# One order of steps for even and one for odd slots on each engine, with the token shift ahead of the value spread

## The chip, the cores and the metric

The kernel runs on one core of a Trainium2 chip. The metric is the device time of one execution in microseconds (us). Engines are named as in the profile: PE is TensorE (PEld its weight loads), DVE is VectorE, ACT is ScalarE, POOL is GpSimd, and SP is the queue from which nearly all transfers are issued (SPq in the rows).

## The reference

A gated cross attention block and then a six-layer local-attention transformer run over 4 batches of 512 tokens with 128 channels, all in float32. Nearly all of the time is in the six layers. Each does this:

```python
for i in range(DEPTH):                                    # 6
    x = attn_layer(shift_tokens(x), Wqkv[i], q_scale[i], k_scale[i], Wo[i]) + x
    x = ffn_layer(shift_tokens(x), ln_g[i], ln_b[i], W1[i], b1[i], W2[i], b2[i]) + x

def attn_layer(x, Wqkv, qs, ksc, Wo):                     # 16 heads of 64 channels
    q, k, v = jnp.split(x @ Wqkv, 3, -1)
    q = l2norm(q) * qs;  k = l2norm(k) * ksc
    q = q * cos * scale + rotate_half(q) * sin * scale    # k with 1/scale
    out = local_attention(q, k, v)                        # windows of 32, each sees itself and the one before
    return out @ Wo
```

`shift_tokens` moves the upper 64 channels one token on. `ffn_layer` is a layer norm, two 128x341 projections, one of them through GELU, their product, and a projection back to 128 channels.

## The kernel before, in words

The layers run as 24 **turns**, one for each batch of each layer (`turns`, line 241), and three more to drain. A turn is 4 **blocks** u of 128 tokens, a block is 4 **slots** s, and two slots, an even and the odd one behind it, make a **duo**, since two groups of heads share the PSUM banks of one call of the score products. One slot projects one chunk of 512 columns of q or k. Work on a chunk or group is spread over later slots by fixed lags (line 62): rotation 1 slot later, norm scaling 3, turning on PE 4, keeping the turned chunk 5, scores and exponents 8, weighing 9, turning the probabilities 10, keeping them 11, weighted values 13. The feed-forward part of a turn runs one and two turns behind (`t1` and `t2` on DVE). Each engine has a function `slot` that issues its steps of one slot in a fixed order written out by hand. Engines are in order and meet only through semaphores. Below, **duo (u, s)** is the one whose even slot is s of block u, and line numbers are those of the profile.

**PE** (`slot`, line 1017). Even slot: the scores of two groups (L1029 a mask product, L1038), which wait until ACT has copied the last weighted values out of the same bank (L722); the chunk projection (L1121, three products, waits for the rotary sum of two chunks back); the value projection of half a block (L1121 again); the turning of one group of probabilities (L1091, waits for POOL's probabilities and until ACT has kept the turned ones before, L668); the feed-forward product of this slot; the turning of a rotated chunk (L1105). Odd slot: weighted values (L1066, wait until ACT has kept the values of this duo, L710), chunk projection, probabilities, feed-forward, chunk. The feed-forward products in even slots are one gate product in slots (0,0) and (0,2) and a linear one in (1,0) (L1182), the projection back in (2,0) (L1159), half of the output projection Wo in (2,2) (L1136), and the mean in (3,0) (L1142).

**ACT** (`slot`, line 656): in a slot the high half of the next block's tokens (L652, slot 0 only, waits for the shifted tokens), the copy of the turned probabilities (L668), GELU with a table load on either side in slot (0,3) (L673, L674), the copy of the turned chunk (L686, L690), four exponents (L698, wait for the row maximum), in even slots the value copy (L710) and the logarithm of the norms (L714), in odd ones the copy of the weighted values (L722), then squares of the chunk (L730), in even slots the seed of the inverse norms (L734), and in (3,0) and (3,1) the feed-forward norm (L739, L742, L744).

**DVE** (`slot`, line 836): the row maximum of the scores (L848), two sine products (L860), the norm sums of the chunk (L867), in even slots the floor of the norms (L874), the cosine product (L881), the rotary sum (L896), the inverse of the exponents' sums (L927, waits for this slot's exponents), and between these one or several of the 512-column feed-forward operations: L842 ahead of the maximum in (0,0); gate copies L950; hidden products L958; L891, L913 and L931 in (3,2); L918 in (3,3); L902 to L905, the input of the feed-forward part, behind the rotary sum in (2,3); the centring L909 behind the rotary sum in (3,0); the residual L942 in (2,0).

**POOL** (`slot`, line 552): probabilities (L563), four small steps of the inverse norms in odd slots, the low half of tokens (L525, odd slot s = 1) and weights (L515), the tables of the next turn, and the scaling of a chunk (L587).

**SP** (`turn`, line 437): in every even slot the value spread `spread_values`, which waits for the value copy of ACT and issues six transfers (L411) and two (L417). The weights of the next layer are loaded in (0,0) (L385). In (2,2), behind the spread, SP waits until all four blocks of shifted tokens have been read and issues the shift of the next turn's tokens, two transfers (L434, L435). Once per layer, from the second on, in the turn i = 1, thirteen transfers of feed-forward weights go out in (2,1), `load_ff` (L392 to L401).

Of the kernel before, what the change touches and what calls it, by code (L numbers as in the profile page):

```python
# [113 lines left out]
def build(nc, x, ctx_mem, mask, g_xattn, g_ffn, xb, wqkv, q_scale, k_scale, wo, ln_g, ln_b, w1, b1, w2, b2,  # L114
          consts, out):
    ctx = ExitStack()
    with ctx:
# [240 lines left out]
        def _(sp):  # L358
# [78 lines left out]
            def turn(layer, i, nominal):  # L437

                it = BATCHES * layer + i
                for u in range(BLOCKS):  # L440
                    for s in range(SLOTS):
                        if (u, s) == (0, 0) and nominal < TURNS - BATCHES:
                            load_pieces(layer + 1, 2 * i, PIECES + 2 * it)
                        ago, half = v_chunk(nominal, u, s)
                        if half is not None:
                            spread_values(BLOCKS * it + u - ago, half, (u - ago) % 2, nominal == 0 and u == ago)
                        if (u, s) == (2, 2) and nominal + 1 < TURNS:
                            sp.wait_ge(shifted_ready, BLOCKS * (it + 1))
                            shift_tokens((i + 1) % BATCHES)
# [26 lines left out]
        def _(pool):  # L476
# [75 lines left out]
            def slot(it, nominal, u, s):  # L552
                K = PER_TURN * it + SLOTS * u + s
                refined = s % 2 == 1 and in_body(nominal, u, s, SCALE)
                pair, n = 8 * it + 2 * u + (s - SCALE) // 2, (s - SCALE) // 2 % 2
                if refined:
                    refine(0, pair, n)
                if in_body(nominal, u, s, WEIGH):

# [6 lines left out]
                if refined:  # L566
                    refine(1, pair, n)
                if s == 1 and nominal * BLOCKS + u + 1 < TURNS * BLOCKS:
                    shift_low((u + 1) % BLOCKS, BLOCKS * it + u + 2)
                split = {(2, 1): 0, (2, 3): 1}.get((u, s))  # L570
                if split is not None and nominal < TURNS - BATCHES:
                    split_low(wqkv_piece(it, split), split, PIECES + 2 * it + split)
                if refined:
                    refine(2, pair, n)
                if s == 3 and u == 1 and nominal + 1 < TURNS:

                    pool.wait_ge(scales_in, 16 * 2)
                    pool.wait_ge(cos_ready, PER_TURN * it)
                    tables(it + 1)
                if refined:  # L580
                    refine(3, pair, n)
                if in_body(nominal, u, s, SCALE):

                    c, cs = K - SCALE, (s - SCALE) % SLOTS
                    pool.wait_ge(summed_ready, c + 1)
                    pool.wait_ge(inv_norm_ready, pair + 1)
# [4 lines left out]
                                       ALU.mult).then_inc(rotated_ready, 1)  # L591

# [3 lines left out]
        def _(act):  # L596
# [59 lines left out]
            def slot(it, nominal, u, s):  # L656
                K = PER_TURN * it + SLOTS * u + s
                pair, n = 8 * it + 2 * u + (s - 2) // 2, (s - 2) // 2 % 2
                if s == 0 and nominal * BLOCKS + u + 1 < TURNS * BLOCKS:

                    after(act, v_ready, 2 * (BLOCKS * it + u - 2))
                    shift_high(it if u < 3 else it + 1, (u + 1) % BLOCKS)
                if in_body(nominal, u, s, KEEP_P):

                    G = K - KEEP_P
                    act.wait_ge(pT_ready, G + 1)
                    after(act, o_ready, duos(it, u, s, KEEP_P) - 1)
                    act.copy(probs_T[:, (s - KEEP_P) % 4, :, :],  # L668
                             ps[:, PS_PT, 0:2 * P].rearrange("p (j q) -> p j q", j=2)).then_inc(pT_kept, 1)
                t = ff_turn(it, nominal, 2)  # L670
                if t is not None and (u, s) == (0, 3):
# [3 lines left out]
                if (u, s) == (2, 0) and nominal < TURNS - BATCHES:  # L675
                    split_next(0, it)
                if in_body(nominal, u, s, KEEP_QK):

# [46 lines left out]
                if (u, s) == (2, 2) and nominal < TURNS - BATCHES:  # L725
                    split_next(1, it)
# [498 lines left out]
```

## Time and profile before

| | |
|---|---|
| median of 3 runs | 1918.75 us (1914.7 to 1925.32) |
| the profiled execution | 1917.85 us |
| its span, first to last instruction | 1916.0 us |
| PE, DVE, ACT, POOL busy | 86%, 79%, 75%, 49% |
| mean granted TensorE clock | 0.969 of full |

How to read it: no engine is busy all the time, so the shares don't tell what bounds the kernel. The slots are the same in each turn, so one turn is read duo by duo: which wait ends last before the next duo's scores start.

### The profile page before, as it was taken

The numbers are of one execution on the slowest core, as the hardware profiler recorded it, in microseconds if no ns is written. First come the engines' busy times: TensorE is split into PE (matmuls) and PEld (weight loads), VectorE is DVE, ScalarE is ACT, GpSimd is POOL, SyncE is SP. The second block draws the span as 40 slices with busy tenths as digits, with TensorE's granted clock in tenths as the row PEclk, the third lists the DMA queues.
The fourth block names the chain that finished last, engine by engine and source line by source line (L and its number), as shares of the span: only waits on it lengthen the run. The fifth ranks groups of instructions, "written<-read, shape, count | busy, mean of one in ns | idle before, by whom it ended". The sixth has DMA issues, their size and how long they took to land.

```text
span 1916.0 us, 79494 instructions
## 1 busy us (share of the span) xinstructions
PE 1645.8 (86%) x30084; PEld 1133.8 (59%) x30084; DVE 1508.1 (79%) x3369; ACT 1436.5 (75%) x5312; POOL 940.2 (49%) x1837
## 2 busy tenths in 40 slices
PE   2579899899898898898998898998889989889976
PEld 1456666666566566566666565665666666566653
DVE  6688887887778778778778687787788788788763
ACT  3378877878778778679778687787687787687771
POOL 1166555555355456455555464554554554445430
PEclk9689999999899999999999999999999999999997
DMA  3012222222222222222222222222222222212110
GB/s 102 22 47 65 56 58 53 54 69 55 55 52 58 58 60 60 62 50 59 57 50 67 60 55 51 52 58 68 59 57 58 49 50 60 59 47 50 49 44 23
DMA packets 203419, 106.27 MB, mean 55 GB/s; under 512 B 33830, under 2 KB 200100, under 8 KB 203044
## 3 DMA queue, kind: packets, MB, share of 16 engines
q1 hardware_dynamic: 203044, 101.19, 21.1%
q8 instruction: 246, 4.03, 1.0%
q14 instruction: 129, 1.06, 0.2%
HBM read 18.38 MB, written 1.05 MB: 10 GB/s over the span
## 4 chain that ended last, share of the span: by engine, by line
PE 38%; DVE 22%; ACT 20%; issue 12%; SPq 6%; DMA 1%; POOL 1%; ACTq 0%; DVEq 0%; POOLq 0%
ACT exps L698 9%; PE ps L1121 8%; PE ps L1136 7%; PE ps L1038 6%; DVE sin_part L860 3%; PE ps L1066 3%; ACT attn_T L722 3%; PE ps L1159 3%; DVE neg_max L848 3%; PE ps L1105 3%; DVE ps L881 3%; PE ps L1029 2%; SPq L411 2%; DVE norm L867 2%; PE ps L1182 2%
## 5 line engine op out<-in xcount | busy, mean ns | idle before, releaser
L698 ACT ACTIVATE exps<-ps,neg_max 128x64 f32<-128x64 f32 x1536 | 464.3, 323 | 159.5 <-DVE neg_max L848 156.3
L563 POOL TENSOR_TENSOR probs<-exps,inv_sum 128x256 f32<-128x256 f32 x384 | 236.1, 615 | 369.1 <-DVE inv_sum L927 360.5
L587 POOL TENSOR_TENSOR rotated<-rotated,twice_inv_norm 128x512 f32<-128x512 f32 x384 | 400.4, 1043 | 28.6 <-POOL twice_inv_norm L549 1.3
L698 ACT ACTIVATION_READ_ACCUMULATOR exps<-ps,neg_max 128x1 f32 x1536 | 328.5, 214 | 0.0
L860 DVE TENSOR_TENSOR sin_part<-ps,rot 128x256 f32<-128x256 f32 x768 | 286.6, 415 | 10.2 <-ACT squares L730 10.2
L1121 PE MATMUL ps<-wqkv_high,shifted_low 128*128 128x512 f32 x576 | 270.5, 470 | 13.9 <-DVE rotated L896 8.0
L896 DVE TENSOR_TENSOR rotated<-ps,sin_part 128x512 f32<-128x512 f32 x384 | 264.9, 690 | 15.3 <-PE ps L1105 4.9
L1105 PEld LDWEIGHTS ps<-const,rotated 128*128 128x128 f32 x1536 | 188.0, 143 | 134.8 <-issue 123.3
L881 DVE TENSOR_TENSOR ps<-ps,rot 128x512 f32<-128x512 f32 x384 | 264.8, 690 | 0.5 <-issue 0.5
L867 DVE TENSOR_REDUCE norm<-squares 128x8 f32<-128x512 f32 x384 | 259.6, 676 | 0.0
L537 POOL TENSOR_TENSOR correction<-seed 128x16 f32<-128x16 f32 x192 | 41.3, 215 | 437.7 <-ACT seed L734 437.7
L1066 PE MATMUL ps<-q_buf,v_moved 64*64 64x32 f32 x9216 | 219.7, 222 | 35.2 <-issue 17.4
L848 DVE TENSOR_REDUCE neg_max<-ps 128x4 f32<-128x256 f32 x384 | 157.9, 411 | 115.3 <-PE ps L1038 113.8
L730 ACT ACTIVATE squares<-ps 128x512 f32<-128x512 f32 x384 | 242.1, 630 | 7.2 <-PE ps L1121 7.2
L1066 PEld LDWEIGHTS ps<-q_buf,v_moved 64*64 64x64 f32 x9216 | 201.1, 136 | 74.4 <-issue 73.9
L1105 PE MATMUL ps<-const,rotated 128*128 128x128 f32 x1536 | 234.8, 276 | 1.4 <-POOL rotated L587 1.3
L1121 PE MATMUL ps<-wqkv_high,shifted_high 128*128 128x512 f32 x576 | 231.4, 402 | 0.0
L1121 PE MATMUL ps<-wqkv_low,shifted_high 128*128 128x512 f32 x576 | 231.3, 402 | 0.0
L1136 PE MATMUL ps<-attn_T,wo_sb 128*128 128x512 f32 x384 | 175.2, 599 | 4.8 <-ACT attn_T L722 4.8
L1091 PE MATMUL ps<-const,probs 128*128 128x128 f32 x768 | 150.2, 278 | 31.2 <-ACT q_buf L668 30.3
L1182 PE MATMUL ps<-ff_in,w_sb 128*114 128x512 f32 (+1 forms) x288 | 151.4, 611 | 27.9 <-DVE gate_sb L958 24.7
L1038 PE MATMUL ps<-k_T,q_buf 64*32 64x64 f32 x12288 | 169.7, 224 | 0.0
(162 smaller groups left out, 3030.2 us busy)
## 6 DMA issues: line engine op xcount, KB each, us to landing
v_moved<-v_tokens SPq DMA_DIRECT2D x768, 64.0 KB, 2.1
v_moved<-v_tokens SPq DMA_DIRECT2D x764, 32.0 KB, 1.9
wqkv_raw<-in_L_ffn_Wqkv_dram SPq DMA_DIRECT2D x48, 192.0 KB, 3.0
wo_sb<-in_L_ffn_Wo_dram SPq DMA_DIRECT2D x6, 512.0 KB, 4.4
shifted<-stream SPq DMA_DIRECT2D x24, 128.0 KB, 2.4
shifted<-stream SPq DMA_DIRECT2D x24, 127.8 KB, 2.4
w_sb<-in_L_ffn_W_dram SPq DMA_DIRECT2D x6, 341.0 KB
out_dram<-x_tok SPq DMA_DIRECT2D x4, 256.0 KB, 2.5
```

Source lines behind the costliest of these rows:

```text
L587: pool.tensor_tensor(rotated[:, cs, :].rearrange("p (h d) -> p h d", h=8), rotated[:, cs, :].rearrange("p (h d) -> p h d", h=8), twice_inv ...
L698: last = act.activation(exps[:, s % 2, j, :], ps[:, scores_bank(s), j * KT:(j + 1) * KT], ACT.Exp, bias=neg_max[:, s % 2, j:j + 1], accum_ ...
L730: act.activation(squares[:, s % 2, :], ps[:, s % 2, :], ACT.Square).then_inc(squares_ready, 1)
L860: last = dve.tensor_tensor(swapped[:, :, h, :], halves[:, :, 1 - h, :], part.to_broadcast([P, 8, HALF]), ALU.mult)
L867: dve.tensor_reduce(norm2[:, cs, :, 0], squares[:, cs % 2, :].rearrange("p (h d) -> p h d", h=8), AX, ALU.add).then_inc(norm2_ready, 1)
L881: dve.tensor_tensor(bank.rearrange("p (h d) -> p h d", h=8), bank.rearrange("p (h d) -> p h d", h=8), rot_table(ct, 0 if cs < 2 else 2, cu ...
L896: dve.tensor_tensor(rotated[:, cs, :], bank, sin_part[:, cs % 2, :], ALU.add).then_inc(summed_ready, 1)
L1038: last = nc.tensor.matmul(ps[window * WINDOW:(window + 1) * WINDOW, scores_bank(side), j * KT:(j + 1) * KT], q_T[head, gu % 2, pair, WINDO ...
L1066: last = nc.tensor.matmul(ps[side * DHEAD:(side + 1) * DHEAD, PS_S if odd else PS_O, at:at + WINDOW], values, probs_T[keys, (s - VALUES + ...
L1105: last = nc.tensor.transpose(ps[:, PS_QKT, P * j:P * (j + 1)], rotated[:, s, P * j:P * (j + 1)], ident)
L1121: last = nc.tensor.matmul(out, x_part[:, u, tokens], w, start=(n == 0), stop=(n == 2))
L1136: last = nc.tensor.matmul(bank, wo_sb[:, j, :], attn_T[:, j, :], start=(j == 0), stop=(j == PAIRS - 1))
```

## The change

Each engine's `slot` is written as named steps and two orders of them, `even_slot` and `odd_slot`. The steps hold the same instructions with the same waits. On POOL and ACT the order that results is the old one. On SP, PE and DVE some steps change place. The new orders (SP's hunk in full; on PE and DVE the two lists, which replace the body of the old `slot`):

```diff
@@ sync: turn @@
+                        if (u, s) == (2, 2) and nominal + 1 < TURNS:
+                            sp.wait_ge(shifted_ready, BLOCKS * (it + 1))
+                            shift_tokens((i + 1) % BATCHES)
                         ago, half = v_chunk(nominal, u, s)
                         if half is not None:
                             spread_values(BLOCKS * it + u - ago, half, (u - ago) % 2, nominal == 0 and u == ago)
-                        if (u, s) == (2, 2) and nominal + 1 < TURNS:
-                            sp.wait_ge(shifted_ready, BLOCKS * (it + 1))
-                            shift_tokens((i + 1) % BATCHES)
@@ tensor @@
+            def even_slot(it, nominal, u, s, K):
+                scores(it, nominal, u, s, K)
+                project_values(it, nominal, u, s)
+                project_chunk(it, nominal, u, s, K)
+                feed_forward(it, nominal, u, s)
+                turn_probs(it, nominal, u, s, K)
+                turn_chunk(it, nominal, u, s, K)
+            def odd_slot(it, nominal, u, s, K):
+                weighted_values(it, nominal, u, s, K)
+                project_chunk(it, nominal, u, s, K)
+                turn_probs(it, nominal, u, s, K)
+                feed_forward(it, nominal, u, s)
...
+                turn_chunk(it, nominal, u, s, K)
@@ vector @@
+            def even_slot(it, nominal, u, s, K, t1, t2):
+                norm_sums(it, nominal, u, s, K)
+                if t2 is not None and (u, s) == (0, 0):
+                    normed_input(t2)
+                largest(it, nominal, u, s, K)
+                sine_products(it, nominal, u, s, K)
+                norm_floor(it, nominal, u, s, K)
+                cosine_product(it, nominal, u, s, K)
+                if t2 is not None and (u, s) == (0, 2):
+                    gate(t2, 2)
+                if t2 is not None and (u, s) == (0, 0):
+                    gate(t2, 0)
+                if t1 is not None and (u, s) == (3, 2):
+                    inverse_std(t1, 0)
+                if t1 is not None and (u, s) == (3, 0):
+                    centre(t1)
+                rotary_sum(it, nominal, u, s, K)
+                if t1 is not None and (u, s) == (3, 2):
+                    inverse_std(t1, 1)
+                inverse_sums(it, nominal, u, s, K)
+                if t1 is not None and (u, s) == (3, 2):
+                    inverse_std(t1, 2)
...
+                if t2 is not None and (u, s) == (2, 0):
+                    block_output(t2)
+            def odd_slot(it, nominal, u, s, K, t1, t2):
+                largest(it, nominal, u, s, K)
+                sine_products(it, nominal, u, s, K)
+                norm_sums(it, nominal, u, s, K)
+                cosine_product(it, nominal, u, s, K)
+                if t2 is not None and (u, s) == (0, 3):
+                    hidden(t2, 0)
+                if t2 is not None and (u, s) == (1, 3):
+                    hidden(t2, 2)
+                if t1 is not None and (u, s) == (3, 3):
+                    scaled_input(t1)
+                if t2 is not None and (u, s) == (0, 3):
+                    hidden(t2, 1)
+                inverse_sums(it, nominal, u, s, K)
+                if t2 is not None and (u, s) == (0, 1):
+                    gate(t2, 1)
+                rotary_sum(it, nominal, u, s, K)
+                if t1 is not None and (u, s) == (2, 3):
+                    block_input(t1)
```

The steps of DVE and the lines that they were: `norm_sums` L867, `normed_input` L842, `largest` L848, `sine_products` L860, `norm_floor` L874, `cosine_product` L881, `gate` L950, `hidden` L958, `inverse_std` L891, L913, L931, `centre` L909, `rotary_sum` L896, `inverse_sums` L927, `scaled_input` L918, `block_input` L902 to L905, `block_output` L942. So on DVE the norm sums move from behind the sine products to the head of the even slot, the centring and the first gate copy move ahead of the rotary sum, and in odd slots the inverse sums and all feed-forward steps but the block input come ahead of the rotary sum, while the block input comes behind everything. On PE, in even slots only, the value projection moves ahead of the chunk projection, and the feed-forward product ahead of the turning of the probabilities.

## Rows read from the trace of the kernel before

**Rows 1.** The page: busy time of each engine, its share of the span.

```profile
PE 1645.8 (86%) x30084; PEld 1133.8 (59%) x30084; DVE 1508.1 (79%) x3369; ACT 1436.5 (75%) x5312; POOL 940.2 (49%) x1837
```

**Rows 2.** Who waited for whom, whole run: us in total, times, longest.

```profile
ACT exps L698 <- DVE neg_max L848: 156.3, 192, 1.9
...
ACT shifted_high L652 <- DMA shifted<-stream: 108.3, 24, 10.8
```

**Rows 3.** Busy by stretch: length, PE, PEld, DVE, ACT, POOL, clock, DMA share, GB/s.

```profile
873.48:881.71 8.23, 7.83 (x155) 5.48 (x156) 8.13 (x19) 6.61 (x28) 3.79 (x9) 1.00 0.38 98
881.71:892.91 11.20, 9.01 (x157) 5.64 (x158) 9.68 (x21) 10.46 (x30) 5.14 (x10) 1.00 0.24 58
892.91:906.78 13.87, 13.08 (x305) 10.08 (x306) 11.77 (x29) 12.84 (x54) 8.18 (x18) 1.00 0.17 43
906.78:928.56 21.78, 21.61 (x324) 13.73 (x325) 14.56 (x34) 14.87 (x58) 13.37 (x25) 1.00 0.25 61
928.56:937.81 9.25, 8.02 (x157) 5.44 (x155) 8.86 (x21) 6.43 (x26) 4.56 (x10) 1.00 0.12 30
937.81:946.49 8.68, 6.15 (x152) 4.84 (x153) 7.24 (x17) 7.53 (x29) 4.03 (x8) 1.00 0.20 48
```

**Rows 4.** Busy time by stretch: the six long duos (3,0), one and the sum.

```profile
479.15:494.46 15.31, 11.88 (x157) 7.90 (x155) 8.97 (x21) 7.53 (x29) 6.09 (x11) 0.67 0.25 60
...
sum 81.46, PE 57.61 PEld 39.75 DVE 52.03 ACT 43.20 POOL 32.13; mean PE 9.60 PEld 6.62 DVE 8.67 ACT 7.20 POOL 5.35
```

**Rows 5.** The chain that ended last, in the second long duo: start, length, what.

```profile
475.86 0.60 SPq L411
...
481.58 0.60 SPq L434
...
482.21 2.35 DMA shifted<-stream
...
485.35 0.66 PE ps L1091 x2
```

**Rows 6.** Timeline of DVE, duos (3,0) and (3,2): start, length, idle before.

```profile
928.33 0.69 DVE L902 TENSOR_TENSOR mid<-ps,stream 128x512 f32<-128x512 f32 x1 [5.28 <-PE ps L1136]
...
930.76 0.43 DVE L848 TENSOR_REDUCE neg_max<-ps 128x4 f32<-128x256 f32 x1
...
933.30 0.69 DVE L896 TENSOR_TENSOR rotated<-ps,sin_part 128x512 f32<-128x512 f32 x1
933.91 0.68 DVE L909 TENSOR_TENSOR ff_in<-ff_in,ps 128x512 f32<-128x512 f32 x1
...
939.18 0.42 DVE L848 TENSOR_REDUCE neg_max<-ps 128x4 f32<-128x256 f32 x1 [1.53 <-PE ps L1038]
...
940.19 0.68 DVE L867 TENSOR_REDUCE norm<-squares 128x8 f32<-128x512 f32 x1
940.90 0.19 DVE L874 TENSOR_REDUCE norm_floored<-norm 128x16 f32<-128x32 f32 x1
...
944.13 0.41 DVE L848 TENSOR_REDUCE neg_max<-ps 128x4 f32<-128x256 f32 x1
```

**Rows 7.** Timeline of ACT at the waits of duos (3,0) and (3,2).

```profile
934.62 0.63 ACT L739 ACTIVATE ff_std<-ff_in 128x512 f32<-128x512 f32 x1 [0.75 <-DVE ff_in L909]
...
944.58 0.31 ACT L698 ACTIVATE exps<-ps,neg_max 128x64 f32<-128x64 f32 x1 [1.12 <-DVE neg_max L848]
```

**Rows 8.** Timeline of ACT in duo (0,2): the first exponent.

```profile
883.49 0.31 ACT L698 ACTIVATE exps<-ps,neg_max 128x64 f32<-128x64 f32 x1 [0.68 <-DVE neg_max L848]
```

**Rows 9.** Timeline of DVE: second maximum of (0,0), first of (0,2), end of (0,2).

```profile
879.37 0.40 DVE L848 TENSOR_REDUCE neg_max<-ps 128x4 f32<-128x256 f32 x1
...
883.04 0.42 DVE L848 TENSOR_REDUCE neg_max<-ps 128x4 f32<-128x256 f32 x1
...
889.98 0.68 DVE L896 TENSOR_TENSOR rotated<-ps,sin_part 128x512 f32<-128x512 f32 x1
...
892.33 0.18 DVE L927 RECIPROCAL inv_sum<-row_sum 128x4 f32<-128x4 f32 x1 [0.24 <-ACT exps L698]
```

More of the change, by code:

```diff
@@ L550, in refine, with normed_probs @@
                                        ).then_inc(inv_norm_ready, 1)
[L552 to L557, printed above, removed]
+            def normed_probs(it, nominal, u, s, K):
                 if in_body(nominal, u, s, WEIGH):
@@ L565, in slot, with inverse_norms, normed_chunk @@
                                        .to_broadcast([P, 4, KT]), ALU.mult).then_inc(probs_ready, 1)
[L566 to L581, printed above, removed]
+            def inverse_norms(it, nominal, u, s, step):
+                if in_body(nominal, u, s, SCALE):
+                    refine(step, 8 * it + 2 * u + (s - SCALE) // 2, (s - SCALE) // 2 % 2)
+            def normed_chunk(it, nominal, u, s, K):
                 if in_body(nominal, u, s, SCALE):
@@ L710, in slot, with log_norms @@
                     act.copy(v_tokens[:, (u - ago) % 2, cols], ps[:, PS_V, :]).then_inc(v_kept, 1)
-                if s % 2 == 0 and in_body(nominal, u, s, 2):
+            def log_norms(it, nominal, u, s):
+                if in_body(nominal, u, s, 2):
+                    pair, n = 8 * it + 2 * u + (s - 2) // 2, (s - 2) // 2 % 2
                     act.wait_ge(floored_ready, pair + 1)
@@ L883, in slot, with rotary_sum @@
                                       ALU.mult).then_inc(cos_ready, 1)
+            def rotary_sum(it, nominal, u, s, K):
+                if in_body(nominal, u, s, ROTATE):
+                    c, cs, cu, ct = chunk(it, u, s, K)
+                    dve.wait_ge(cos_ready, c + 1)
+                    after(dve, qkT_ready, c - 3)
+                    dve.tensor_tensor(rotated[:, cs, :], ps[:, cs % 2, :], sin_part[:, cs % 2, :], ALU.add
+                                      ).then_inc(summed_ready, 1)
@@ L932, in slot @@
-                if t2 is not None and (u, s) == (0, 1):
-                    gate(t2, 1)
+                    inverse_std(t1, 0)
[7 more added lines that the diff above has]
+                    inverse_std(t1, 2)
@@ L1015, in _, with scores @@
             pe.wait_ge(setup_pool, 1)
-            def slot(it, nominal, u, s):
-                K = PER_TURN * it + SLOTS * u + s
-                half = s % 2
-                if s % DUO == 0 and in_body(nominal, u, s, SCORE):
+            def scores(it, nominal, u, s, K):
+                if in_body(nominal, u, s, SCORE):
                     gu, half = (u - 2) % BLOCKS, s // DUO
```

242 lines of the change are left out of this document (161 added, 81 removed).

## The prediction

> **What bounds the kernel now.** I read the busy shares first: four engines between 49% and 86% [rows 1], so no engine is the bound throughout. Then the list of waits: ACT waits 108.3 us in 24 pieces for the shifted tokens, up to 10.8 us in one, and 156.3 us for row maxima of DVE [rows 2]. Which of these waits cost something shows only in the order of time, so I cut a turn of 73.01 us where the scores of each duo start [rows 3] and ask for each piece what releases the next scores.
>
> - Duos (1,0) and (1,2) together, 13.87 us: PE 13.08 and ACT 12.84 busy, both nearly full. Duos (2,0) and (2,2), 21.78 us: PE 21.61 busy. Here PE, or the round from scores over exponents to the copied values, is the bound, and a new order of the same work gives nothing.
> - Duo (0,0), 8.23 us: DVE is busy 8.13. Duo (0,2), 11.20 us: ACT is busy 10.46 with GELU and its table loads, and its first exponent had waited 0.68 us for DVE [rows 8].
> - Duo (3,0), 9.25 us, and (3,2), 8.68 us: nobody is full (DVE 8.86 and 7.24). DVE's own order is on the chain. In (3,0) ACT waits for the centring until 934.62, in (3,2) for the second maximum until 944.58, 1.12 us [rows 7].
>
> All turns look like this one, but six of the 24 have a longer duo (3,0). Their sum is 81.46 us, one of them 15.31 against 9.25 [rows 4, 3]. The chain through it [rows 5] starts in SP's queue: the value spread from 475.86, the first token transfer only at 481.58, the second at 482.21 with 2.35 us to land. Then ACT takes the tokens, then copies the turned probabilities, and only then PE turns the next ones, at 485.35. In this order the mean product stands behind that. In the 18 other turns the same wait of ACT ends before anything needs it. Five of the six are the turns with thirteen weight transfers ahead of the spread on SP; the sixth is the first turn, where duos are short and SP is still behind.
>
> **SP and the turning on PE.** Two issues move ahead of eight. The spread took from 475.86 to 481.58, so the tokens go out 5.72 us sooner [rows 5]. The condition for the shift (the low half of the fourth block) is met in POOL's slot (2,1), while the spread waits for ACT's value copy of slot (2,2), so by the order of the slots the new place of the wait holds nothing up; behind the waiting instruction only the spread is queued. The spread moves back by the two issues, 1.26 us (481.58 to 482.21, twice). It is wanted by weighted values seven slots on, some 30 us by the durations of rows 3, so this costs nothing; the cover would have to shrink to under 2 us before it did. The tokens then land at 475.86 + 0.63 + 2.35 = 478.84, and the duo starts at 479.15. The first instruction that was held up, PE's turning at 485.35, now also stands behind the mean, so what ACT still owes doesn't hold the mean. What is late next is DVE's chain, as in the other turns. So I take the whole excess: 81.46 - 5 x 9.25 - 6.94 (a short duo, half of 13.87, for the first turn) = **28.3 us**. Bounds: if the tokens land late behind the small weight transfers, a third of it stays (19); if the two PE duos that follow also get back the half clock (the granted clock was 0.67 in the long duo and 1.00 in rows 3), 31.
>
> The Trainium skill's page "TensorE: Matmul & The Clock Gate", section "Part 1: The HAM clock gate", has half the clock as the state of an idle engine, and the full one only once it is busy. By that rule part of the excess is products at half speed, and closing the gap ahead of them returns that too; the lengths in rows 4 hold both, so the sum is the same by rule and row, and only the upper bound leans on it.
>
> **DVE in duo (3,0).** Before: input of the feed-forward part from 928.33, inverse sums, maximum at 930.76, sine, norm sums, floor, cosine, rotary sum 933.30, centring 933.91 to 934.59, and ACT's square at 934.62 [rows 6, 7]. After: the inverse sums are gone from ahead of the maximum (0.18, their length in rows 9), the norm sums come in ahead of it. These are 0.68 long, and 0.6 from start to start when the next operation doesn't need them (why 0.08 less, below). So the maximum and with it the even exponents move back by 0.4. The centring moves forward by the inverse sums and the rotary sum (933.91 - 933.30 = 0.61), together 0.8. ACT had idled 0.75 us ahead of its square; with its own chain 0.4 later it now is what ends last, and reaches the square 0.75 - 0.4 = 0.35 us sooner, read against the end of the wait 0.3 to 0.5. I take **0.4 us** a turn. The mean must be there by then: PE does it sooner, since one turning of probabilities comes behind it (0.66 us at a low clock in rows 5, some half of it here). That turning in turn is wanted by ACT only in the odd slot.
>
> **DVE in duo (3,2).** DVE idles 1.53 us until the scores are there, at 939.18, and then runs without a break to the second maximum, 944.13 [rows 6], for which ACT waits. The norm sums, now ahead of the maximum, need only the squares of the slot before, which ACT makes right after it has copied the weighted values, while PE computes the scores. They fall into the 1.53 us. The stretch from 939.18 shrinks by 940.90 - 940.19 = **0.7 us**, and ACT's wait of 1.12 us allows all of it [rows 7].
>
> **DVE in duos (0,0) and (0,2).** From the second maximum of (3,2) to the first of (0,2) DVE never idles, so here the norm sums ahead of the first maximum hide under nothing. After, the first maximum of (0,0) comes 0.4 to 0.6 later against the start of the chain, its second 0 to 0.4 sooner, as the norm sums are then done. Between 879.37 and 883.04 [rows 9] the norm sums of the next slot are added, 0.6, and the first gate copies and inverse sums only change places. So the first maximum of (0,2) is 0.2 to 0.6 us later, ACT had waited for it anyway [rows 8], and the GELU behind it and the start of the next duo move with it. The closer value depends on gaps: an operation that needs the one ahead starts 0.03 us after its end (940.19 + 0.68, then 940.90), one that doesn't 0.08 before it (933.30 + 0.69, then 933.91) [rows 6]. The new order puts a stranger between such pairs four times here. I take a **loss of 0.3 us** a turn, between 0.1 and 0.7.
>
> The Trainium skill's page "VectorE: DVE Perf Modes", section "The DRAIN you can't avoid", speaks against counting on this: it says that the next operation doesn't start until the pipe is empty, and that a semaphore adds nothing. The rows disagree by 0.11 us a pair. Were the page right for this kernel, it would be the third rival below.
>
> **What moves and costs nothing.** The inverse sums ahead of the rotary sum in odd slots make the sum wait for the exponents; after GELU it stood at 889.98 and the inverse sums at 892.33 [rows 9], so it comes over 2.35 us later. PE's next chunk projection needs it, but stands behind the scores, which start at 892.91 [rows 3], and now also behind the value projection. The sum is done at 892.33 + 0.18 + 0.69 = 893.2, 0.3 us into the scores: the cover is the rest of the scores and the value projection. The same cover holds for the hidden and scaling steps ahead of the rotary sum. The value projection first gives ACT's value copy more room; the chunk projection then ends where the value projection did, and ACT comes to the squares only after value copy and logarithm. If that cover went, it would cost at most what one value projection takes, in duos (1,0) and (1,2). POOL gets inverse sums sooner and idles anyway at 49%.
>
> **The sum.** 28.3 + 24 x (0.4 + 0.7 - 0.3) = 28.3 + 19.2 = 47.5 us off 1917.85 us, the profiled execution, which is its span of 1916.0 and 1.85 us around it; it stands 0.9 us under the median of 1918.75. Against the median: 1918.75 - 47.5 = **1871 us**. Its own range, with 19 to 31 us for the long duos and 0.4 to 1.1 us a turn: 1861 to 1890.
>
> **The rivals.**
> 1. The reordering on DVE nets nothing: norm sums ahead of a maximum cost wherever DVE is behind, and (3,0) and (0,0) give back what (3,2) wins. For it: both end on DVE's chain. Against: the idle 1.53 us. Only the long duos go: 1918.75 - 28.3 = 1890 us.
> 2. The change doesn't do what it says on SP: tokens issued right behind the weight transfers land late, or the wait for POOL moves them back, and the long duos stay. For it: the weight transfers are many and small. Against: the 2.35 us to land. 1918.75 - 19.2 = 1900 us.
> 3. The gaps on DVE don't close (the skill's rule): 0.6 for 0.7 in (3,2), a loss of 0.7 for 0.3 in (0,0) and (0,2), so 0.3 a turn: 1918.75 - 28.3 - 7.2 = 1883 us.
> 4. Slower: the rotary sum behind the exponents of the GELU slot. If PE's chunk projection then stood for all of the 2.35 us, in every turn, that is 24 x 2.35 = 56 us lost: 1871 + 56 = 1927 us. It decides from the point where DVE ends the rotary sum later than PE the scores and the value projection of (1,0). For it: the wait is real. Against: 893.2 is 0.3 us into the scores.
>
> **How the numbers follow.** Forecast 0.58, rival 1 0.15, rival 2 0.08, rival 3 0.12, rival 4 0.05, and 0.02 for some clock luck that leaves it where it was. About 0.5% is what a measurement of this kernel can tell from no change. All but the last two lie more than 0.5% (9.6 us) below: faster 0.93; of rival 4 half is under its full price, so slower 0.04, same 0.03. The range takes in the forecast's own and rivals 1 and 3: 1858 to 1893, the ends by the bounds of the terms with 3 us for the clock.
>
> **What would show it.** In the profile after, the wait of ACT for shifted tokens should be near 0 of 108.3 us, and no duo (3,0) longer than the others; it should be about 8.9 us, (3,2) about 8.0, (0,0) and (0,2) together 19.7 for 19.43. The idle time of DVE ahead of the maximum in (3,2) should shrink from 1.53 to under 1 us, with the norm sums in its place. The prediction is wrong if ACT still waits for tokens, if PE idles ahead of a chunk projection for DVE's rotary sum, or if the first exponents of (0,2) come later than 0.7 us against before.

## The result and the profile after

Four runs of the changed kernel have a median of 1855.55 us (1855.19 to 1858.77), four of the kernel before 1922.03 us (1914.7 to 1929.92). The ratio is **0.9657**, with an interval from 0.9614 to 0.97: 3.4% faster. The forecast was 1871 us in a range from 1858 to 1893, so the sign and most of the size were right and the time is 2.45 us below the range. The profiled execution of after took 1858.77 us, with a span of 1857.0 us and a mean clock of 0.985 (before: 1916.0 and 0.969). The difference of the spans, 59.0 us, is accounted for below; the forecast's sum for it was 47.5. By the medians the gain is larger, 66.5 us: the profiled execution of before is one of its quicker ones (in 19 later runs of it the median is 1921.82 us, and the mean clock goes from 0.974 in the quickest, 1911.07 us, to 0.961 in the slowest, 1926.23), and that of after is the slowest of four. What separates these executions of before was not traced, so the last 7.5 us have no account.

The page of after, busy time by engine (of before [rows 1]):

```profile
span 1857.0 us, 79494 instructions
...
PE 1609.6 (87%) x30084; PEld 1124.7 (61%) x30084; DVE 1502.3 (81%) x3369; ACT 1431.6 (77%) x5312; POOL 933.0 (50%) x1837
```

The counts are the same. PE is busy 36 us less with the same products, while the mean granted clock rose by 0.016, which over the span is some 30 us (an estimate, 0.016 x 1900).

After, who waited for whom: us in total, times, longest (against [rows 2]):

```profile
ACT exps L735 <- DVE neg_max L930: 167.7, 174, 2.4
...
ACT shifted_high L685 <- DMA shifted<-stream: 22.3, 6, 4.7
```

The wait for tokens fell from 108.3 us in 24 pieces to 22.3 us in six (one ahead of the first turn, and the five turns with weight transfers), so not to near 0. "ACT still waits for tokens" was one of the prediction's own signs of being wrong. The wait for row maxima grew from 156.3 to 167.7 us.

After, one turn with thirteen weight transfers, cut where the scores of (0,0), (0,2), (1,0) with (1,2), (2,0) with (2,2), (3,0) and (3,2) start; columns as in [rows 3]:

```profile
990.13:998.32 8.19, 7.67 (x155) 5.48 (x156) 8.07 (x20) 6.64 (x28) 4.01 (x9) 1.00 0.36 97
998.32:1009.82 11.50, 8.99 (x159) 5.68 (x158) 9.20 (x20) 10.33 (x30) 4.84 (x10) 1.00 0.23 56
1009.82:1023.63 13.81, 13.03 (x305) 10.05 (x305) 12.82 (x32) 12.83 (x54) 8.11 (x18) 1.00 0.19 46
1023.63:1045.35 21.72, 21.55 (x325) 13.94 (x325) 13.97 (x33) 14.43 (x56) 14.94 (x27) 1.00 0.27 61
1045.35:1054.25 8.90, 7.83 (x158) 5.56 (x155) 8.49 (x20) 6.79 (x28) 2.78 (x7) 1.00 0.34 83
1054.25:1062.14 7.89, 6.09 (x152) 4.84 (x152) 7.54 (x18) 7.52 (x29) 4.07 (x9) 1.00 0.21 50
```

This is a turn in which duo (3,0) was long before [rows 4]. It now takes 8.90 us like all the others. (3,2) is 7.89 for 8.68, (0,0) 8.19 for 8.23, (0,2) 11.50 for 11.20. In the same way all 24 turns of both traces, each duo from its first score product to the next one's:

| duo | sum before, us | sum after, us | difference | forecast |
|---|---|---|---|---|
| (3,0) | 247.90 | 211.69 | -36.2 | -37.9 |
| (3,2) | 204.55 | 190.39 | -14.2 | -16.8 |
| (0,0) | 201.18 | 195.19 | -6.0 | } together |
| (0,2) | 263.64 | 270.04 | +6.4 | } +7.2 |
| (2,0) | 204.39 | 199.63 | -4.8 | 0 |
| (2,2), (1,0), (1,2) | | | -0.3 | 0 |
| ahead of the first scores | 105.96 | 105.21 | -0.8 | 0 |
| from the start of the last scores on | 54.06 | 50.84 | -3.2 | 0 |
| sum | | | -59.1 | -47.5 |

SP in the same turn of after, from the issue of the last weights on:

```profile
1043.03 0.43 SPq L401 DMA_DIRECT2D b_sb<-in_L_ffn_b_dram  x1
1043.50 0.53 SPq L434 DMA_DIRECT2D shifted<-stream  x1
1044.07 0.60 SPq L435 DMA_DIRECT2D shifted<-stream  x1
1044.71 4.66 SPq L411 DMA_DIRECT2D v_moved<-v_tokens  x6
```

And ACT in the duo (3,0) behind it:

```profile
1046.53 0.30 ACT L685 CAST shifted_high<-shifted 128x128 fp32r<-128x128 f32 x1 [4.72 <-DMA shifted<-stream]
...
1048.52 0.31 ACT L735 ACTIVATE exps<-ps,neg_max 128x64 f32<-128x64 f32 x1 [0.92 <-DVE neg_max L930]
```

The second token transfer goes out at 1044.07 and ACT has its tokens at 1046.53, 2.46 us later and 1.2 us into the duo. The idle time of 4.72 us looks large in the list of waits and costs nothing: the exponents behind it wait for DVE until 1048.52 in any case.

The chain that ended last, through the start of that duo (start, length, what):

```profile
1047.34 0.69 DVE norm L962
1048.06 0.44 DVE neg_max L930
1048.73 0.57 ACT exps L735 x4
...
1051.03 0.57 ACT ff_std L790
...
1052.44 1.19 ACT exps L735 x8
1053.63 0.48 ACT attn_T L774
1054.25 0.38 PE ps L1181 x2
```

Compare [rows 5]: SP is no longer on the chain. What ends the duo is now ACT's own order, set off by the maximum, and ahead of the maximum stand the norm sums that the change put there (0.69 us). The centring, for which ACT waited before [rows 7], is not on the chain.

DVE around (3,0), which starts at 973.21 in this turn, and (3,2), which starts at 982.12 (of before [rows 6]):

```profile
975.20 0.69 DVE L962 TENSOR_REDUCE norm<-squares 128x8 f32<-128x512 f32 x1
975.92 0.42 DVE L930 TENSOR_REDUCE neg_max<-ps 128x4 f32<-128x256 f32 x1
...
977.11 0.70 DVE L982 TENSOR_TENSOR ps<-ps,rot 128x512 f32<-128x512 f32 x1
977.72 0.68 DVE L1007 TENSOR_TENSOR ff_in<-ff_in,ps 128x512 f32<-128x512 f32 x1
...
982.50 0.69 DVE L962 TENSOR_REDUCE norm<-squares 128x8 f32<-128x512 f32 x1 [0.20 <-ACT squares L783]
983.45 0.42 DVE L930 TENSOR_REDUCE neg_max<-ps 128x4 f32<-128x256 f32 x1 [0.26 <-PE ps L1190]
984.45 0.18 DVE L971 TENSOR_REDUCE norm_floored<-norm 128x16 f32<-128x32 f32 x1
984.64 0.70 DVE L982 TENSOR_TENSOR ps<-ps,rot 128x512 f32<-128x512 f32 x1
...
987.77 0.41 DVE L930 TENSOR_REDUCE neg_max<-ps 128x4 f32<-128x256 f32 x1
```

In (3,2) the norm sums lie in the idle time that stood there before, and 0.26 us of it are left ahead of the maximum. From maximum to maximum DVE takes 987.77 - 983.45 = 4.32 us; before it was 944.13 - 939.18 = 4.95.

### The profile page after: what moved, and what is told of

Its sections match the earlier page's. It is cut to its first block, busy times and chain, and to the rows that moved or that the text cites. A ratio compares the mean times of both kernels' runs of the same rounds, so it can differ in the third digit from the quotient of the medians.

```text
span 1857.0 us, 79494 instructions
## 1 busy us (share of the span) xinstructions
PE 1609.6 (87%) x30084; PEld 1124.7 (61%) x30084; DVE 1502.3 (81%) x3369; ACT 1431.6 (77%) x5312; POOL 933.0 (50%) x1837
## 4 chain that ended last, share of the span: by engine, by line
PE 47%; ACT 28%; DVE 14%; issue 10%; SPq 1%; DMA 0%; ACTq 0%; DVEq 0%; POOL 0%
ACT exps L735 12%; PE ps L1312 11%; PE ps L1327 9%; PE ps L1190 6%; PE ps L1221 4%; PE ps L1350 4%; ACT attn_T L774 3%; PE ps L1373 3%; PE ps L1268 3%; PE ps L1181 3%; DVE neg_max L930 2%; ACT v_tokens L749 2%; PE ps L1255 2%; ACT gate_sb L708 2%; DVE rotated L991 2%
## 5 line engine op out<-in xcount | busy, mean ns | idle before, releaser
L735 ACT ACTIVATE exps<-ps,neg_max 128x64 f32<-128x64 f32 x1536 | 466.7, 329 | 168.2 <-DVE neg_max L930 167.7
L735 ACT ACTIVATION_READ_ACCUMULATOR exps<-ps,neg_max 128x1 f32 x1536 | 339.0, 221 | 0.0
L953 DVE TENSOR_TENSOR sin_part<-ps,rot 128x256 f32<-128x256 f32 x768 | 287.3, 416 | 15.6 <-ACT squares L783 15.6
L1268 PEld LDWEIGHTS ps<-const,rotated 128*128 128x128 f32 x1536 | 181.3, 141 | 57.4 <-issue 55.2
L700 ACT COPY q_buf<-ps 128x256 f32<-128x256 f32 x384 | 156.9, 409 | 71.0 <-PE ps L1255 71.0
L1255 PEld LDWEIGHTS ps<-const,probs 128*128 128x128 f32 x768 | 106.4, 139 | 108.4 <-issue 71.9
```

What stands on the lines that cost most here:

```text
L735: last = act.activation(exps[:, s % 2, j, :], ps[:, scores_bank(s), j * KT:(j + 1) * KT], ACT.Exp, bias=neg_max[:, s % 2, j:j + 1], accum_ ...
L953: last = dve.tensor_tensor(swapped[:, :, h, :], halves[:, :, 1 - h, :], part.to_broadcast([P, 8, HALF]), ALU.mult)
L1268: last = nc.tensor.transpose(ps[:, PS_QKT, P * j:P * (j + 1)], rotated[:, s, P * j:P * (j + 1)], ident)
```

## The experiments

Two kinds: the kernel before with one part of the change alone, and the changed kernel with one thing put back or altered. All ratios are to the kernel before. The diffs are against the kernel before in the first four, against the changed one in the others.

**The token shift alone** (in `turn` on SP):

```diff
+ if (u, s) == (2, 2) and nominal + 1 < TURNS: ... shift_tokens(...)
  spread_values(...)
- if (u, s) == (2, 2) and nominal + 1 < TURNS: ... shift_tokens(...)
```

> The kernel before with one part of the change: on SP the token shift of slot (2,2) ahead of the value spread. Theory (the queue of SP makes the six long duos): they fall to 9.25 and 6.9 us, ACT's wait for shifted tokens from 108 us to under 10, the time by 28.3 us, and a further 2 to 5 us if the low-clock duos (0,0) of the kernel before follow from the long ones: ratio 0.983 to 0.985. The other duos keep 8.62, 13.17, 9.25, 8.60, 8.23, 11.22 us. Rival (tokens land late behind the small weight transfers): a third or more of the excess stays, ratio 0.990.

1887.81 us, ratio 0.9824 (0.9806 to 0.9843). Of the duos (3,0), 23 take 9.25 us and the first, in the short turn, 6.97; their sum is 219.64 for 247.90: 28.3 us less. (0,0) stays at 8.23 and (0,2) at 11.19. Rival 2 falls, and the term of 28.3 us is shown by itself in the two profiled executions. The medians differ by more, 34.0 us, and the interval of the ratio (30 to 37 us) leaves 28.3 just outside. ACT still waits 21.9 us for tokens, where I had expected under 10. And four duos (0,0) are still long. One of them, columns as in [rows 3]:

```profile
930.21:939.39 9.18, 9.18 (x155) 6.49 (x156) 8.83 (x20) 7.44 (x29) 4.40 (x9) 0.81 0.34 92
```

The granted clock is 0.81 over this stretch, a mix of the two levels, 2.4 and 1.2 GHz. The duo ahead of it was an ordinary one. My upper bound of 31 us had tied the half clock in the duos that follow to the long ones; here it comes without them.

**PE's order of feed-forward and turning alone** (even slot; the value projection stays second):

```diff
  project_chunk(...)
  project_values(...)
+ feed_forward(...)
  turn_probs(...)
- feed_forward(...)
  turn_chunk(...)
```

> The kernel before with one part of the change: in even slots PE does the feed-forward product ahead of the turning of the probabilities. Theory (duo (2,0) was bound by DVE's residual, which waits for the projection back, and the drain by the same product): (2,0) falls from 8.62 to 8.44 us, 4.3 us in 24 turns, and the end by 2.3 us. In the long duos (3,0) the mean no longer waits for ACT, but ACT's exponents still wait for the tokens, 3.8 us longer than in an ordinary one, so the excess falls from about 6 to about 4 us each: 5 to 9 us in all. Ratio 0.992 to 0.994. Rival (PE is the bound in (2,0), as the prediction said): (2,0) stays at 8.62 us.

1917.33 us, ratio 0.997 (0.9958 to 0.9983). The long duos are no shorter: 85.2 us for 81.46. The expectation for them (5 to 9 us less) was wrong, and so was that for the end of the run: what follows the last scores is 0.4 us shorter and not 2.3. The chain that ended last, of this kernel, through one of them:

```profile
481.75 0.60 SPq L434
...
482.39 2.34 DMA shifted<-stream
```

Behind it the chain goes over ACT's tokens (484.80), its copy of the turned probabilities and eight exponents, from 485.75 on, to the weighted values. The mean is no longer held, but all exponents of the duo stand behind the tokens in ACT's queue, and they set its end. On the other hand (2,0) shrinks in nearly every turn: sum 200.16 us for 204.39, median 8.45 for 8.62. These 4.2 us are nearly the 4.8 of the table, and it is PE's order alone that makes them, in a duo where I had taken PE as the bound.

**DVE's order alone** (the two lists of DVE as in the change, SP and PE as before):

> The kernel before with one part of the change: DVE's new orders for even and odd slots. Theory (each duo by its own last wait): (3,0) 9.25 to 8.9, (3,2) 8.60 to 8.0, (0,2) 11.22 to 11.5, the rest as before, 0.7 us a turn or 17 us, long duos stay long: ratio 0.991. Rival (the norm sums ahead of the maximum give back what they win): (3,2) falls, (3,0) and (0,0) rise, ratio 0.998 to 1.002.

1895.26 us, ratio 0.9868 (0.9844 to 0.9891). Medians: (3,0) 8.91, (3,2) 8.01, (0,0) 8.19, (0,2) 11.50, the values of after. The long duos stay, with 11.80 to 14.94 us. No duo (0,0) is at a low clock here: their sum is 195.23 us, that of after. I had expected 17 us; the spans differ by 25.0 (1916.0 to 1891.0), and 4.9 us of that are these duos without a low clock. PE waits for the rotary sum ahead of its chunk projection in 26 places (10.2 us in all; 11 places and 8.0 us before), and no duo is longer by it than in after.

**PE's value projection alone** ahead of the chunk projection, and **after with the two put back**:

> The kernel before with one part of the change: in even slots PE does the value projection ahead of the chunk projection. Theory: no duo ends on either of the two, so nothing: ratio 0.998 to 1.002. Rival (the squares of ACT wait for the later chunk): duos (1,0) and (1,2) grow by up to 0.7 us each, ratio up to 1.017.

> The changed kernel with the chunk projection ahead of the value projection again. Theory: the later rotary sums of the new odd order reach PE during the scores, so nothing or up to 0.2 us in (0,0) and (1,0): ratio 0.966 to 0.969. Rival (the value projection is what covers the rotary sum): PE stands in each duo behind an odd slot with a feed-forward step, 0.5 us or more a turn in (0,2), (1,0) or (2,0), ratio 0.972.

1914.81 us, ratio 0.9978 (0.9958 to 0.9998), and 1858.78 us, ratio 0.9669 (0.9637 to 0.97). By medians the duos are those of the kernel each started from. The first interval reaches from just under no change to 0.4%, and of the 6.5 us between the two spans, 3.2 are shorter long duos (3,0), whose length changes from execution to execution; the second interval holds after's own ratio. So the step is worth nothing to 0.2%. It is not without effect: with the chunk projection put back ahead of it, PE waits 8.9 us in 22 places for DVE's rotary sum, where the changed kernel has 6.5 us in 7. So it gives the cover that the prediction took it to give, but without it the wait cost next to nothing.

**After with the token shift behind the spread again:**

> The changed kernel with SP's old order, the token shift behind the value spread. Theory (the queue of SP alone makes the long duos; it is additive to the rest): six long duos (3,0) come back, 25 to 31 us together, the other duos keep 8.44, 8.90, 8.00, 8.19, 11.49 us: ratio to the kernel before 0.980 to 0.984. Rival (PE's turning behind the mean would have removed part of them by itself): under 15 us come back, ratio 0.974 or less.

1891.79 us, ratio 0.9851 (0.9821 to 0.9881). Six long duos are back, 13.11 to 16.09 us; everything else is as in after. By medians the shift is worth the same whether the other parts are there or not (36 us here, 34 us alone). By the duos (3,0) of the profiled executions it is 35.3 us here and 28.3 alone: more came back than the 25 to 31 I had expected, and one trace of each doesn't tell whether the other parts make the long duos longer or the executions differ.

**After with the probabilities turned ahead of the feed-forward product again:**

> The changed kernel with PE's turning of the probabilities ahead of the feed-forward product in even slots again. Theory (in (2,0) the projection back sets DVE's residual and with it the maximum and the exponents of the odd slot): (2,0) goes back from 8.44 to 8.62 us, 4 us in all, the first duo after the last turn's scores again waits for POOL's probabilities, 2 to 3 us; (3,0) by up to 0.2 us a turn if the mean is then late. Ratio 0.969 to 0.971. Rival (PE is the bound in (2,0), a new order gives nothing): (2,0) stays at 8.44 us, ratio 0.966.

1865.07 us, ratio 0.9713 (0.9681 to 0.9746). The duos (2,0) are back at 8.63, sum 203.79 us for 199.63; (3,0) keeps 8.89. The four parts alone give 1.76 + 1.32 + 0.30 + 0.22 = 3.6%, together they give 3.4%: they add up within their intervals. At the end of the run two of the parts do need each other. The chain that ended last in the kernel before, behind its last scores (1861.94):

```profile
1865.25 0.61 POOL probs L563
...
1867.06 0.66 POOLq L117
1867.72 0.64 PE ps L1091 x2
1868.36 4.99 PE ps L1159 x6
```

and in the changed kernel, with its last scores at 1806.16:

```profile
1809.32 1.14 PE ps L1221 x64
1810.46 0.37 PE ps L1255 x2
1810.83 4.27 PE ps L1350 x6
```

Before, the last projection back stands on PE behind a turning that waits for POOL, and starts 1868.36 - 1861.94 = 6.42 us after the scores; in the changed kernel it is 1810.83 - 1806.16 = 4.67 us. With PE's old order it is 6.42 again, and the wait for POOL is back on the chain; with DVE's new order alone it is 6.47.

**After with the odd slots of DVE as before** (rotary sum first, inverse sums late):

```diff
  def odd_slot: ... cosine_product(...)
  hidden(t2, 0) in (0,3)
- hidden(t2, 2) in (1,3)
+ rotary_sum(...); block_input in (2,3)
  scaled_input in (3,3); hidden(t2, 1) in (0,3)
  inverse_sums(...); gate(t2, 1) in (0,1)
- rotary_sum(...); block_input in (2,3)
+ hidden(t2, 2) in (1,3)
```

> The changed kernel with DVE's old order in odd slots (rotary sum ahead of inverse sums, scaling, second hidden product and gate copy). Theory: duos (3,0) and (3,2) hardly change except that the inverse sums come back between the block input and the maximum in (3,0), 0.1 to 0.2 us a turn; (0,0) and (0,2) within 0.2 us. Slower than the changed kernel by 0 to 10 us, ratio 0.966 to 0.971. Rival (the odd order carries the gain of (3,0) and (3,2)): 0.975.

1863.76 us, ratio 0.9696 (0.9669 to 0.9724). (3,0) is 8.97 for 8.90, (0,0) 8.33 for 8.19, (0,2) 11.42 for 11.49; what follows the last scores takes 54.3 us for 50.84. Its chain there:

```profile
1813.38 1.30 ACT exps L735 x8
...
1814.71 0.04 DVE inv_sum L936
...
1814.81 0.75 DVE gate_sb L1111
...
1815.60 5.49 PE ps L1350 x6
```

With the inverse sums ahead of it on DVE, the last hidden product waits for the exponents, and the projection back starts 5.79 us after the scores (1809.81). So the two new orders, PE's and DVE's in odd slots, are both needed for the 4.67.

**After with the norm sums behind the sine products again, in all even slots:**

```diff
  def even_slot:
- norm_sums(...)
  ...
  largest(...); sine_products(...)
+ norm_sums(...)
  norm_floor(...); cosine_product(...)
```

> The changed kernel, but with the norm sums behind the sine products in all even slots. Theory: as the one with three such slots, but (3,2) loses 0.6 us again, 14 us in all: ratio 0.962 to 0.966, about that of the changed kernel. Rival (the head of the slot is what wins in all duos): 0.972 or more.

1849.57 us, ratio 0.9622 (0.9596 to 0.9648). (3,0) is 8.43, (0,0) 7.97, (0,2) 11.20, and (3,2) 8.53. The price of the norm sums ahead of a maximum is read directly: 0.47 us in (3,0), 0.22 in (0,0), 0.29 in (0,2), together 0.98. Their gain in (3,2) is 0.53. So this move, made in all even slots as the change makes it, costs more than it wins: without it the kernel is 6 us faster (1849.57 for 1855.55). What the new order on DVE gains comes from the other moves. Against the kernel before, (3,0) is 0.82 us shorter here, which is the centring's 0.8 of the prediction by itself, and (0,0) 0.26; (0,2) is as it was.

**The norm sums late in (0,0), (0,2) and (3,0) alone, early elsewhere:**

```diff
  def even_slot:
- norm_sums(...)
+ late = (u, s) in ((0, 0), (0, 2), (3, 0))
+ if not late: norm_sums(...)
  ...
  sine_products(...)
+ if late: norm_sums(...)
```

> The changed kernel, but in slots (0,0), (0,2) and (3,0) the norm sums stand behind the sine products, as before the change. Theory (ahead of the maximum they cost where DVE has no idle time): against the changed kernel (0,0) and (0,2) together fall by about 0.55 us (until the gate copy L1103 holds GELU), (3,0) by about 0.35, so 20 us in all and a ratio to the kernel before of 0.955 to 0.958. Rival (the place of the norm sums matters only in (3,2)): no difference from the changed kernel, 0.966.

**1833.19 us**, ratio 0.9537 (0.951 to 0.9564), 22 us faster than the changed kernel. Four stretches of it, (3,0), (3,2), (0,0), (0,2):

```profile
961.97:970.40 8.43, 7.86 (x157) 5.55 (x155) 8.27 (x20) 6.44 (x26) 2.46 (x7) 1.00 0.12 30
970.40:978.29 7.89, 6.09 (x151) 4.84 (x152) 7.71 (x18) 7.54 (x29) 4.46 (x9) 1.00 0.42 114
978.29:986.27 7.98, 7.64 (x155) 5.55 (x156) 7.95 (x20) 6.72 (x28) 3.88 (x9) 1.00 0.37 100
986.27:997.48 11.21, 8.99 (x159) 5.68 (x157) 9.20 (x20) 10.39 (x30) 5.02 (x10) 1.00 0.23 57
```

It keeps the short (3,2) and pays nothing in the other three. By medians that is 0.47 + 0.10 + 0.22 + 0.28 = 1.07 us a turn, 25.7 in 24 turns, near the 24.7 us by which its span (1832.3) is shorter. The price of the norm sums ahead of the maximum was in my working (0.4 in (3,0), 0.3 in the other two), as a term taken off the gain, and the change could have had the gain without it.

## Why the prediction was right, and where it was not

**The token shift, right in what it removes, wrong in when the tokens come.** 28.3 us were forecast and 28.3 measured in the profiled execution with that part alone, where the short turn (6.97 us for 6.94) and the five others come to the length of their neighbours; the two figures use the same trace of before, and the medians give 34. I had the tokens landing at 478.84, ahead of the duo, and ACT's wait near 0. In the five turns with weight transfers ACT gets them 2.41 to 3.13 us after their issue, in four of the five 0.39 to 1.19 us after the duo has begun and in the fifth 0.15 us ahead of it, and ACT still idles for 22.3 us in all. This is harmless since the exponents wait for DVE anyway, as the turn shown has it. The working had DVE's chain as the next thing late, but it had no number for how late the tokens may be, so that they stay inside it is in part luck.

**DVE in (3,0), right.** 8.9 us were forecast; it is 8.90 for 9.25, 0.35 a turn for 0.4. Both halves are shown: with the norm sums moved back it is 8.43, so the centring gives 0.82 (0.8 forecast) and the norm sums take 0.47 (0.4 forecast). The chain shows what I argued, ACT's own order in the centring's place.

**DVE in (3,2), right in place, a little large.** The idle time ahead of the maximum took in the norm sums, and the duo went from 8.58 to 8.00, 14.2 us in 24 turns for 16.8. With the norm sums late it is 8.53, so they are what does it. The term of 0.7 was read from 940.19 to 940.90, a start to start with the floor between two long operations. The cosine product now starts 984.64 - 984.45 = 0.19 us after the floor, where it was 0.10 before (the latter from the rows between those of [rows 6]); I didn't try what holds it. The stretch from maximum to maximum shrank by 4.95 - 4.32 = 0.63.

**(0,0) and (0,2), right in the net by luck, wrong in the clock.** The forecast was a loss of 0.3 us a turn, 7.2 in all. By medians it is +0.28 in (0,2) and -0.04 in (0,0), 0.24 a turn. Two misses meet in it: the norm sums ahead of the two maxima take 0.51 us, and the moves that I had as changing places only (the gate copy, the inverse sums and the odd slots) give 0.27 back. And the sum is only +0.4 us, since in the kernel before five of the 24 duos (0,0) took 9.17 to 9.33 us with PE at a lower clock, and none does after: 4.9 us. I had the clock as an upper bound only, tied to the long duos, and that tie is refuted: with the token shift alone four such duos remain, with DVE's order alone none. The Trainium skill's page "TensorE: Matmul & The Clock Gate", section "Part 1: The HAM clock gate", has the half clock as what follows an idle engine. The traces agree only so far that the duo (3,2) ahead is the one in which PE idles most (busy 6.15 of 8.68 us [rows 3]); they don't show what tells apart the turns in which the half clock comes. Which step of DVE's order removes it stays open: with the norm sums late in all even slots, (3,2) is as long as before (8.53), PE idles 2.4 us in it as before, and there is still none; with DVE's old order in the odd slots there is none either.

**(2,0), the step that failed.** "Here PE, or the round from scores over exponents to the copied values, is the bound, and a new order of the same work gives nothing." It gave 4.8 us, of which 4.2 by PE's order alone. PE was not what set the end. DVE, ACT and the next scores of the kernel before, around the middle of one duo (2,0) that starts at 980.72:

```profile
986.32 0.75 DVE L942 SCALAR_TENSOR_TENSOR stream<-ps,b_sb,mid 128x512 f32<-128x512 f32 x1 [0.96 <-PE ps L1159]
...
986.99 0.41 DVE L848 TENSOR_REDUCE neg_max<-ps 128x4 f32<-128x256 f32 x1
...
987.43 0.31 ACT L698 ACTIVATE exps<-ps,neg_max 128x64 f32<-128x64 f32 x1
...
988.60 0.59 ACT L722 COPY attn_T<-ps 128x512 f32<-128x512 f32 x1
...
989.34 0.38 PE L1029 MATMUL ps<-band_bf,ident_bf 128*128 128x256 bf16 x2
```

and of the changed kernel, in a duo that starts at 951.58:

```profile
956.97 0.75 DVE L1036 SCALAR_TENSOR_TENSOR stream<-ps,b_sb,mid 128x512 f32<-128x512 f32 x1 [1.47 <-PE ps L1350]
...
957.63 0.41 DVE L930 TENSOR_REDUCE neg_max<-ps 128x4 f32<-128x256 f32 x1
...
958.10 0.32 ACT L735 ACTIVATE exps<-ps,neg_max 128x64 f32<-128x64 f32 x1
...
959.27 0.61 ACT L774 COPY attn_T<-ps 128x512 f32<-128x512 f32 x1
...
960.04 0.38 PE L1181 MATMUL ps<-band_bf,ident_bf 128*128 128x256 bf16 x2
```

DVE's residual waits for PE's projection back, the odd maximum stands behind the residual on DVE, ACT's exponents behind the maximum, and the next scores behind ACT's copy of the weighted values. With the turning behind the projection back the residual starts 956.97 - 951.58 = 5.39 us into the duo for 5.60 before, and the duo takes 8.46 us for 8.62. In both rows the scores start 0.15 to 0.16 us after ACT's copy ends (988.60 + 0.59 to 989.34, 959.27 + 0.61 to 960.04), and in all 24 turns of both traces 0.14 to 0.16. PE was busy 8.60 of 8.62 us and so looked like the bound (the profile's own chain through this duo, too, stays on PE); but the ends of its products are modelled, and its weight loads stood idle for 0.22 us ahead of the scores before and not after. I read the full engine and did not ask what released the next scores, which I did for (3,0). The second half of my sentence had the round in it, but I then treated it as one that no order could shorten. That the residual is the link is read from the rows; the run with PE's order alone shows that this order is what shortens the duo.

**Both ends of the run, left out.** 0.8 us ahead of the first scores and 3.2 us behind the last were in no term. For the drain 1.75 us (6.42 - 4.67) have the cause shown above: two waits that are hidden in the turns are not hidden once the next turn's work is gone. The rest I can't split; the granted clock there is 0.79 before and 0.85 after (a pair of mean products takes 2.02 us in one trace and 1.14 in the other). The five traces with both new orders take 48.7 to 50.8 us behind the last scores, the seven others 51.5 to 54.3. The stretch ahead of the first scores takes 103.67 to 106.82 us over the twelve traces, without regard to the change, so its 0.8 us is no more than their spread.

**The sum.** Left out: 4.8 in (2,0), 4.9 of the clock, 4.0 at the ends; mis-sized: 1.9 too much loss in (0,0) and (0,2), 2.6 + 1.7 too much gain in (3,2) and (3,0). That is 15.6 - 4.3 = 11.3 us, against 59.0 - 47.5 = 11.5. The measured time lies 2.45 us below the range, and each of the three that I had put at nothing is larger than that: PE's order in (2,0), the half clock in (0,0) and the ends. My range had no room for them, as I had bounded the terms I had and gave 3 us to the rest. (Its upper end is also off by a little: the bounds of the terms on DVE add up to 0.3 us a turn at the least, not 0.4.)

**The rivals.** Rival 1 (DVE's order nets nothing) is refuted by that part alone, 1.3% faster. Its mechanism is real all the same: the norm sums cost 0.98 us a turn in three duos and win 0.53 in one. (3,0) is shorter only because the centring gives 0.82. Rival 2 is refuted by the token shift alone. Rival 4 too: in the changed kernel no chunk projection of PE stands for the rotary sum in (1,0) and (1,2), which keep 6.9 us each, and giving DVE's odd slots their old order makes the kernel slower by 8 us, not faster. Rival 3 was that an operation that doesn't need the one ahead would start no sooner than one that does. In the rows of after the centring follows the cosine product at 977.72 - 977.11 = 0.61 us, while a dependent one took 0.71 [rows 6], so the gaps do close. The two terms don't decide it: in (3,2) the gain of 0.6 is what the rival gave, and the loss in (0,0) and (0,2), 0.7 by the rival, is 0.24 only with the 0.27 that the other moves gave back. The Trainium skill's page "VectorE: DVE Perf Modes", section "The DRAIN you can't avoid", says that the next operation doesn't start until the pipe is empty, and adds that one that isn't held starts earlier; the rival took the first part alone. The 0.61 us from start to start, of an operation recorded as 0.70 long (977.11), show an overlap.

## What to carry to other kernels

Ahead of a row maximum on which exponents wait, put only work that falls into idle time there: the same move was worth 0.53 us in one slot and cost 0.22 to 0.47 in three others. Made for all slots it lost 6 us, and deciding it slot by slot gave 22 us more than that. A duo whose engine is busy to 99% can still end by another engine's chain, so ask for each stretch what releases the next one before calling it bound. On a queue that issues transfers in order, send first what someone waits for soonest, and remember that an engine idling ahead of an in-order step may cost nothing if the next step waits longer.

## What the hardware showed that was not expected

- **Half clock in a kernel that hardly idles.** Granted clock 0.5 within the turns: between the first and the last scores ten stretches with 47.8 us in all before, five with 17.1 us with the token shift alone, none in the changed kernel. Two kinds were mixed in one number, those of the long duos and those of (0,0), where PE had idled some 2.5 us in the duo ahead (8.68 less 6.15, [rows 3]) and hardly at all in (0,0) itself. Each of the latter cost about 1 us, but for one in the last turn with the token shift alone, where the duo kept its 8.23 us.
- **A gain in starts on DVE.** A 128x512 operation that doesn't need the one ahead starts 0.61 us after it, one that does 0.71. The floor of 128x16 took 0.10 us to the next start before and 0.19 with its place changed.
- **A transfer of 128 KB within the chip** landed 2.34 us after its issue behind the value spread. From issue to ACT's use of the tokens it was 2.43 us there (482.21 to 484.64) and 2.41 to 3.13 us right behind thirteen small weight transfers, up to 0.7 us more. That says little, since the landings in the trace of before go from 2.31 to 4.08 us.
